# Fetching one tile of rows in 32 with one-hot products on TensorE

**Profile.** One profiled execution on the slowest core, in us unless ns is written; L12 is line 12 of the kernel. 1 busy time (PEld: TensorE's weight loads), 2 busy tenths in 40 slices (PEclk: granted clock), 3 DMA queues, 4 the chain that ended last, 5 costly groups with the idle time before them and its releaser, 6 DMA issues.

```text
span 540.6 us, 10831 instructions
## 1 busy us (share of the span) xinstructions
PE 458.9 (85%) x3141; PEld 378.8 (70%) x3141; DVE 361.7 (67%) x1042; ACT 109.3 (20%) x286; POOL 399.2 (74%) x424
## 2 busy tenths in 40 slices
PE   6887999999987878977897788889787888777986
PEld 5775888888866667766676666777666676666865
DVE  6887878787775575575566566566656665765764
ACT  6871112121111111111111111111111111111110
POOL 7776777777777777777777777777777777777770
PEclk9989999999999998899899999899999899999889
DMA  9881221222112122122212122122222222212221
GB/s 249 268 316 50 55 62 50 63 53 63 53 49 63 53 53 62 49 53 63 53 49 63 53 53 63 50 52 63 53 53 58 53 53 63 53 50 62 53 53 29
DMA packets 25245, 38.73 MB, mean 72 GB/s; under 512 B 7213, under 2 KB 17581, under 8 KB 24853
## 3 DMA queue, kind: packets, MB, share of 16 engines
q0 software_dynamic: 13312, 27.30, 19.3%
q1 hardware_dynamic: 11925, 11.34, 6.5%
HBM read 35.13 MB, written 3.47 MB: 71 GB/s over the span
## 4 chain that ended last, share of the span: by engine, by line
POOL 56%; issue 21%; PE 12%; DVE 5%; DMA 2%; DVEq 2%; POOLq 1%; SPq 0%
POOL y_src L346 53%; PE agg_ps L832 3%; POOL y_src L332 3%; PE fc_ps L772 2%; PE agg_ps L828 2%; PE w_ps L777 2%; DVE prod L675 1%; DVE sel L564 1%; DVE prod L678 1%; DMA y_src<-x_dram,idx_sb 1%; DVEq L660 1%; DMA y_src<-y_table,idx_now 1%; POOLq L343 1%; PE flush_ps L811 1%; PE win_ps L759 1%
## 5 line engine op out<-in xcount | busy, mean ns | idle before, releaser
L346 POOL DMA_INDIRECT y_src<-y_table,idx_now x400 | 378.7, 947 | 123.6 <-issue 121.4
L828 PEld LDWEIGHTS agg_ps<-sel,prod 128*128 128x128 f32 x832 | 103.2, 191 | 142.9 <-issue 142.8
L828 PE MATMUL agg_ps<-sel,prod 128*128 128x42 f32 x832 | 107.9, 280 | 68.5 <-DVE prod L675 68.1
L672 DVE TENSOR_TENSOR prod<-w_ps,y_src 128x256 f32<-128x256 f32 x104 | 44.2, 425 | 152.8 <-DMA y_src<-y_table,idx_now 128.7
L564 DVE SCALAR_TENSOR_TENSOR sel<-win_ps,dst_rel,ea_sb 128x168 f32<-128x168 f32 x416 | 134.4, 386 | 5.9
L419 ACT ACTIVATE h_sb<-fc_ps 128x512 f32<-128x512 f32 x105 | 62.8, 598 | 351.2 <-PE fc_ps L772 351.2
L832 PE MATMUL agg_ps<-sel,prod 128*128 128x126 f32 x832 | 121.3, 290 | 0.0
L777 PE MATMUL w_ps<-c_sb,h_sb 128*128 128x128 f32 x840 | 117.5, 285 | 2.0 <-DVE out_sb L589 2.0
L772 PE MATMUL fc_ps<-len_sb,fc_sb 128*128 (+1 forms) x212 | 110.0, 601 | 0.0
L777 PEld LDWEIGHTS w_ps<-c_sb,h_sb 128*128 128x128 f32 x840 | 107.3, 200 | 2.6 <-issue 2.4
L832 PEld LDWEIGHTS agg_ps<-sel,prod 128*128 128x128 f32 x832 | 103.7, 196 | 0.0
(11 more groups left out here) (92 smaller groups left out, 159.8 us busy)
## 6 DMA issues: line engine op xcount, KB each, us to landing
y_src<-y_table,idx_now POOLq DMA_INDIRECT x400, 2.5
len_sb<-lengths_dram SPq DMA_DIRECT2D x3, 1024.0 KB, 11.9
out_dram<-out_sb SPq DMA_DIRECT2D x14, 128.0 KB, 1.9
y_table<-xn SPq DMA_DIRECT2D x6, 256.0 KB
ea_sb<-edge_at_dram SPq DMA_DIRECT2D x1, 840.0 KB, 6.5
out_sb<-x_dram SPq DMA_DIRECT2D x1, 832.0 KB, 7.9
out_sb<-x_dram SPq DMA_DIRECT2D x1, 512.0 KB, 5.0
fc_sb<-fc_w_dram SPq DMA_DIRECT2D x1, 512.0 KB, 8.5
```

The lines of the kernel that those rows point to most:

```text
L346: pool.indirect_dma_start(y_src[:, slot, t, 0:FEAT], None, y_table[:, :], bass.IndirectOffsetOnAxis(idx_now[:, slot, t:t + 1], 0),).then_i ...
L672: nc.vector.tensor_tensor(pr[:, :, :, 0, :], w[:, :, 0:2, :], y[:, :, 0:1, :].to_broadcast([P, TQ, 2, MUL]), ALU.mult)
L828: nc.tensor.matmul(agg_ps[i][:, 0:WIN], prod[:, i, t, 0, :], sel[:, i, t, 0, :], start=(t == 0), stop=(t == TQ - 1))
```

**Old kernel.**

| what | value |
|---|---|
| time, median of 3 runs | 545.52 us (543.83 to 546.67) |
| the profiled execution | 542.75 us, its span 540.6 us |
| TensorE, VectorE, GpSimd, ScalarE busy | 85%, 67%, 74%, 20% of the span |
| chain that ended last, by engine | GpSimd 56%, issue 21%, TensorE 12%, VectorE 5% |
| VectorE idle before the first product of a quad | 152.8 us, 128.7 of it ended by a gather's landing |
| gathers from `y_table` on GpSimd | first starts 26.63 us, last 527.38 us |
| GpSimd's wait for the index copy of the ninth quad | 1.33 us, ends at 48.09 us |
| TensorE's first matmul in the loop of turns | 43.48 us |
| four 128x128 fp32 activations on ScalarE | 1.28 us |
| end of the last quad's products on TensorE | 534.0 us |

**Task.**

```python
h = jnp.maximum(_layernorm(x, axis=-1), 0.0)
...
s0, s1 = _fctp(x0, x1, node_attr, W_sc0, W_sc1)
y0, y1 = _fctp(x0, x1, node_attr, W_l10, W_l11)
h = jax.nn.silu(edge_length_embedded @ W_fc1 * (1.0 / math.sqrt(N_BASIS)))
w = h @ W_fc2 * (1.0 / math.sqrt(N_HID))
x0s = y0[edge_src]
x1s = y1[edge_src]
mid0a = w1 * x0s * ea0
mid0b = w4 * jnp.einsum('eum,em->eu', x1s, ea1) * (1.0 / math.sqrt(3.0))
mid1a = (w2 * x0s)[:, :, None] * ea1[:, None, :]
mid1b = w3[:, :, None] * x1s * ea0[:, None, :]
agg = jax.ops.segment_sum(edge_features, edge_dst, num_segments=N)
...
z0, z1 = _fctp(m0, m1, node_attr, W_l20, W_l21)
out0 = c_s * s0 + c_x * z0
out1 = c_s * s1 + c_x * z1
```

**Patch.** The last tile of slot 7, one of the 32 tiles of each turn, is no longer gathered. Its 128 source numbers are loaded into all partitions (`src_sb`, one DMA a turn). For each of the 25 chunks of the table ScalarE computes |source - node number| and then Relu(1 - that), which is 1 where a source is that node and 0 elsewhere (`hot`, in six groups of 5, 4, 4, 4, 4 and 4 chunks, two buffers). TensorE multiplies each chunk's one-hot matrix by the chunk of `y_sb` and accumulates all 25 in `rows_ps`, one group in each of the first six steps of a turn, and ScalarE copies the result into the slot. The row of window places that VectorE reads from PSUM moves from the bank of `win_ps` to spare columns of the two `agg_ps` banks.

```diff
 STD_AT = 3
+HOT_CUTS = (0, 5, 9, 13, 17, 21, 25)
+HOTS = len(HOT_CUTS) - 1
+HOT_MAX = max(b - a for a, b in zip(HOT_CUTS, HOT_CUTS[1:]))
 WARM = 12
...
         y_sb = xn
+        src_sb = sb("src_sb", [P, P], i32)
+        hot = sb("hot", [P, 2, HOT_MAX * P])
         ones = sb("ones", [P, P])
...
         last_ps = [flush_ps, w_ps[0]]
-        iota_ps = win_ps[:, 0:WIN]
+        rows_ps = win_ps[:, 0:FEAT]
+        iota_ps = [a[:, NK * WIN:(NK + 1) * WIN] for a in agg_ps]
         y_ps = w_ps + agg_ps
...
             load_lengths(0)
+            sp.dma_start(src_sb[:, :], src_rows[:, 0:P]).then_inc(s_src, 16)
...
                     turn = r * TURNS + b
+                    sp.wait_ge(hot_apart, turn * HOTS + HOTS)
+                    sp.sem_inc(src_begun, 1)
+                    sp.dma_start(src_sb[:, :], src_rows[:, bass.ds((b + 1) * P, P)]).then_inc(s_src, 16)
                     sp.wait_ge(flushed, turn * 2 + 4)
...
                 slot = (j + EARLY) % SLOTS
-                for t in range(TQ):
+                for t in range(TQ if slot < SLOTS - 1 else TQ - 1):
                     pool.indirect_dma_start(
...
             clear_agg(nc.scalar, 4)
+
+            def one_hot(g, n):
+
+                act.wait_ge(hot_read, n + 1)
+                act.sem_inc(hot_begun, 1)
+                lo, hi = HOT_CUTS[g], HOT_CUTS[g + 1]
+                for c in range(lo, hi):
+                    last = nc.scalar.activation(hot[:, g % 2, (c - lo) * P:(c - lo + 1) * P], src_sb[:, :],
+                                                ACT.Abs, bias=node_neg[:, c:c + 1], scale=1.0)
+                last.then_inc(hot_apart, 1)
+                act.wait_ge(hot_apart, n + 1)
+                both = hot[:, g % 2, 0:(hi - lo) * P]
+                nc.scalar.activation(both, both, ACT.Relu, bias=1.0, scale=-1.0).then_inc(hot_made, 1)
+
+            def mapped_rows(turn):
+
+                act.wait_ge(hot_read, turn * HOTS + HOTS + 2)
+                nc.scalar.copy(y_src[:, SLOTS - 1, TQ - 1, 0:FEAT], rows_ps).then_inc(rows_mapped, 1)
+
+            act.wait_ge(s_src, 16)
+            one_hot(0, 0)
             act.wait_ge(s_rounds, 1)
...
                         stage(bass.ds((b * BODY + j + AHEAD) * TQ, TQ), (j + AHEAD) % SLOTS)
+
+                        turn = r * TURNS + b
+                        if j < HOTS - 1:
+                            one_hot(j + 1, turn * HOTS + j + 1)
+                        if j == HOTS:
+                            mapped_rows(turn)
+                        if j == BODY - 1:
+                            act.wait_ge(s_src, turn * 16 + 32)
+                            act.sem_inc(hot_begun, 1)
+                            one_hot(0, turn * HOTS + HOTS)
...
-            nc.vector.tensor_copy(iota_ps, iota).then_inc(s_iota, 1)
-            dve.wait_ge(s_iota, 1)
             dve.wait_ge(s_zero, 5)
             dve.wait_ge(s_early, EARLY)
+            dve.wait_ge(s_skip, len(GROUPS))
+            for places in iota_ps:
+                last = nc.vector.tensor_copy(places, iota)
+            last.then_inc(s_iota, 1)
+            dve.wait_ge(s_iota, 1)
...
                         dve.wait_ge(fc2_done, step + 1)
-                        dve.wait_ge(gathered[j], turn * (16 * TQ) + 16 * TQ)
+                        tiles = TQ if j < SLOTS - 1 else TQ - 1
+                        dve.wait_ge(gathered[j], turn * (16 * tiles) + 16 * tiles)
+                        if j == SLOTS - 1:
+                            dve.wait_ge(rows_mapped, turn + 2)
                         w = w_ps[i][:, :].rearrange("p (t k u) -> p t k u", t=TQ, k=4)
...
-                        build_sel((quad + 1) * TQ, (j + 1) % 2, iota_ps)
+                        build_sel((quad + 1) * TQ, (j + 1) % 2, iota_ps[1 - i])
                         for k, at in enumerate(FLUSH_AT):
...
+            def map_rows(g, turn):
+
+                pe.wait_ge(hot_made, turn * HOTS + g + 1)
+                if g == 0:
+                    pe.wait_ge(rows_mapped, turn + 1)
+                lo, hi = HOT_CUTS[g], HOT_CUTS[g + 1]
+                for c in range(lo, hi):
+                    last = nc.tensor.matmul(rows_ps, hot[:, g % 2, (c - lo) * P:(c - lo + 1) * P], y_sb[:, c, :],
+                                            start=(c == 0), stop=(c == CHUNKS - 1))
+                last.then_inc(hot_read, 1)
+
+            pe.sem_inc(hot_read, 2)
+            pe.sem_inc(rows_mapped, 1)
             pe.wait_ge(s_len, 16 * (len(LEN_CUTS) - 1))
...
                         fc1(bass.ds((b + (j + 2) // BODY) * QE, QE), (j + 2) % BODY, i)
+                        if j < HOTS:
+                            map_rows(j, r * TURNS + b)
...
             for _ in range(WARM_END):
-                last = nc.tensor.matmul(w_ps[1][:, :], ones[:, :], h_t[:, 0:4, :].rearrange("p c f -> p (c f)"),
+                last = nc.tensor.matmul(w_ps[1][:, :], ones[:, :], y_sb[:, 0:4, :].rearrange("p c f -> p (c f)"),
                                         start=True, stop=True)
...
     consts[:HID, C_FC2:C_FC2 + P] = L0_gnn_W_fc2
+    consts[:, C_NODE:C_NODE + CHUNKS] = -np.arange(NP, dtype=f).reshape(CHUNKS, P).T
     consts[:, C_IDENT:C_IDENT + P] = np.eye(P, dtype=f)
...
     src_p = padded(src, E)
+    last_tiles = src_p.reshape(TURNS, BODY * QE)[:, -P:]
+    last_tiles = np.concatenate([last_tiles, last_tiles[:1]]).reshape(-1)
     dst_p = np.concatenate([dst, np.repeat(dst[-1:], E - EDGES)])
...
         "src_idx": tiles(src_p, AHEAD * TQ),
+        "src_rows": np.broadcast_to(last_tiles, (P, last_tiles.size)),
         "dst_tiles": tiles(dst_p, TQ),
```

More of the change, by code:

```diff
@@ L70 @@
 assert SLOTS_C == 2 * PAIRS and PAIRS > TURNS
+assert HOT_CUTS[-1] == CHUNKS and HOTS < BODY - 1
 C_SELF = math.sin(math.pi / 8) / math.sqrt(MUL)
@@ L101, with edge_conv_program @@
 C_FC2 = C_ATTR + SLOTS_C
-C_COLS = C_FC2 + P
-def edge_conv_program(nc, x, consts, fc1_w, src_idx, dst_tiles, dst_quads,
+C_NODE = C_FC2 + P
+C_COLS = C_NODE + CHUNKS
+def edge_conv_program(nc, x, consts, fc1_w, src_idx, src_rows, dst_tiles, dst_quads,
                       edge_at, lengths, y_table, out):
@@ L130, in edge_conv_program @@
         fc2_sb = c_sb[:, C_FC2:C_FC2 + P]
+        node_neg = c_sb[:, C_NODE:C_NODE + CHUNKS]
         stats = sb("stats", [P, COLS, 6])
@@ L193, in edge_conv_program @@
         s_len = sem("s_len")
+        s_src = sem("s_src")
         s_ones = sem("s_ones")
@@ L228, in edge_conv_program @@
         agg_done = sem("agg_done")
+        src_begun = sem("src_begun")
+        hot_begun = sem("hot_begun")
+        hot_apart = sem("hot_apart")
+        hot_made = sem("hot_made")
+        hot_read = sem("hot_read")
+        rows_mapped = sem("rows_mapped")
         summed = sem("summed")
```

**Effect.** New time over old: 0.9745, so faster.

The changed kernel takes 531.18 us (median of 6 runs), the kernel before 543.91 us on the same chip; the ratio is 0.9745, 95% interval 0.9721 to 0.9769. The median of the other five is 530.69 us. The profiled execution took 529.94 us and spans 528.1 us, 12.5 us less than the span before.

The account below looks back on a forecast made before the run. The prediction took GpSimd's gathers to bound the loop: 545.5 - 16.3 us for 13 gathers removed + 1.2 us at the start = 530.4 us, plus 0.6 us for TensorE being late, 531 us; range 527.5 to 537.5 us.

Parts of the forecast that it names:

- GpSimd would still set the end, with a thin margin: Gather loop: GpSimd's 38.9 us a turn against TensorE's 35.7; its last gather moves from 527.4 to about 512 us.
- 35.7 us a turn: TensorE in the loop: a turn of 30.1 us plus 5.6 us for 50 added matmul instructions.
- 38.9 us: GpSimd in the loop: 31 gathers a turn at 1.256 us each.
- The slower outcomes that the forecast named, 538 and 559 us: TensorE in the loop: clock 0.96 gives 37.1 us a turn, 0.92 gives 38.8; slower than before had chance 0.05.
- the 43.5 us of the forecast: TensorE at the loop's start: from here thirteen turns end at 507.6 us if it is never idle.
- The start: ScalarE makes the first one-hots before the index copy at 41.00 us; GpSimd stalls some 2 us, charged 1.2 us.
- a stall before the change that would swallow part of it: GpSimd at the loop's start: 1 us it already waited at 48.1 us, counted against the some 2 us stall.
- The 0.6 us allowed for moments when TensorE is late: TensorE in the loop: 0.6 us added to the sum of 530.4 us, giving 531 us.
- 545.5 us: Whole kernel: the time before the change from which the forecast's sum starts.

**Why the prediction was right.**

The main cause of the gain, from 543.91 to 531.18 us, is that GpSimd, which issues one gather after another for the whole loop and sets the end of the kernel, has 13 gathers fewer to issue. Gathers start 1.25 us apart, so this is worth 16.2 us, of which a later start of the loop takes back 3 to 4 us. Putting the 13 gathers back, with all the new work on the other engines kept, took 546.98 us against 531.18 us, 15.8 us more; leaving out the new work and keeping the 31 gathers took 527.43 us. The time follows GpSimd's last gather: in six kernels whose last gather starts between 511.6 and 530.2 us the end comes 13.2 to 13.4 us behind it.

Point by point:

- That GpSimd would still set the end, with a thin margin, held. TensorE was reckoned at 35.7 us a turn and took 35.5 us (274 instructions, at 309 in 40 us), against 38.7 us for 31 gathers (reckoned at 38.9 us, with the stalls of the start shared out over the gathers). It starts the loop behind GpSimd, which has by then issued 12 gathers from the table, and gains 3.2 us a turn; it has no idle time until about 402 us of 528. Four extra products a turn on TensorE that nobody reads, 11.6 us of work in all, left the time at 531.29 us, with the end 1.0 us further behind the last gather; eight, 23.3 us of work, took 543.43 us, 12.3 us more. The spare time was therefore about 11 us.
- The clock that might have upset this did not fall in the loop: it is 1.00 in every window from 60 us on. The slower outcomes that the forecast named, 538 and 559 us at clocks of 0.96 and 0.92, did not come about. At the loop's very start it did fall: TensorE was idle for 5.06 us behind the first one-hots, began at 44.89 us and not at the 43.5 us of the forecast, and was granted 0.50 up to 48.46 us. The forecast left this out; it cost spare time and not the end.
- The start was the term that was mis-sized. It was charged with 1.2 us, and GpSimd's added stalls there are 3.85 us. The forecast had ScalarE's 2.6 us of one-hot work ahead of the first index copy, and a stall before the change that would swallow part of it. In the trace the copy moved by 3.73 us, from 41.00 to 44.73 us: 2.3 us of one-hots, 0.6 us of handing over, and 1.48 us in which ScalarE stood idle ahead of them although their source numbers had been asked for at 8.1 us, less 0.7 us by which ScalarE reached this point earlier. The reason was not tried by itself, but code and traces agree on it: the one-hots wait for their buffer to be free, and TensorE signals this for the first time only when VectorE has read the last products made ahead of the loop. In both kernels, with the index copy second and with it first, the one-hots start 0.22 us after that reading ends, and with the copy first the profile names this signal as what they waited for. And the stall that should have swallowed 1 us was still there, 1.02 us, for the next index copy came late too. With the index copy put ahead of the first one-hots the stall of 4.50 us was gone and the kernel took 527.02 us.
- The 0.6 us allowed for moments when TensorE is late were not spent. With the index copy first the kernel takes 527.02 us, with 31 gathers and without any one-hot work 527.43 us: beyond the start, the work on TensorE and ScalarE costs nothing that the runs can resolve.
- The total agreed partly by luck. From the 543.91 us that the kernel before took beside the changed one, 16.2 us less 3.85 us leave 531.5 us; the forecast began at 545.5 us, and these 1.6 us too much and the unspent 0.6 us made up for most of the 2.65 us missing from the start.

The trap in this case is the profile after. TensorE is busy for 96% of the span, GpSimd for 73%, and the chain that ended last is 65% TensorE. The Trainium skill, page "Perfetto Trace Analysis", section "Identifying the Most-Contended Engine", calls the engine of highest occupancy the most contended and the one to work on first, and would have TensorE's headroom judged by its share of the peak arithmetic and by the busy share of its weight loads. The weight loads are busy for 85% here, still more than GpSimd's 73%. The runs decide otherwise: taking 53 us of busy time off TensorE gained no more than moving one index copy. GpSimd's 73% is a full queue, since 0.30 us between two gathers counts as idle: 0.947 us of every 1.25 us is 76%. And the chain, followed back from the end, turns at about 375 us onto TensorE, which worked there without a pause but on a backlog that it had time to clear.

**What to carry to other kernels.**

A producer that issues without a pause and a consumer that works off a backlog are both "never idle", and neither busy shares nor the chain tells which one sets the end. Follow the producer's last item: if the end keeps its distance to it from kernel to kernel, the producer sets it, and extra work on the consumer (here four products a turn) shows how much is spare. When work is given to an idle engine ahead of a loop, look at what that engine does next for the bottleneck; here the order of two items on ScalarE was worth 3 to 4 us of the 16.

**What the runs showed of the hardware.**

TensorE's granted clock was steadier with more work. Before the change it was 1.00 while TensorE was never idle, and 0.91 to 0.96 in five of the nine windows of 40 us from 140 to 500 us, in which it was idle for 5 to 7 us; the other four show 1.00, three of them with 8.0 us idle, so idle time alone does not say which. After it, the clock is 1.00 in each window from 60 us on, also where 2 us in 40 were idle. With the new work taken out again and 31 gathers kept, it was 0.95 to 0.97 in four of eleven windows; with the new work and all 32 gathers, 0.96 in one. After 5.06 us without a matmul, at the start of the loop, the changed kernel was granted 0.50 for 3.6 us, and eight matmuls of the edge weights took 2.07 us; before the change, behind 1.96 us without a matmul, they took 1.15 us at a granted 1.00. In a dip of the kernel before, at 343 us, the same eight took 1.92 us, against 1.06 us at the upper of the clock's two levels (2.4 GHz). The Trainium skill, page "TensorE: Matmul & The Clock Gate", Part 1, has the throttled state as the default, which activity releases; the traces agree in the direction: 1.00 wherever a window of 40 us had no idle time, 0.50 behind 5.06 us of idle time. The dips show no cost in the kernel before, as GpSimd set its end: in the window with 0.91 it is busy for 30.25 us of 40, as in those with 1.00.

The gathers were not slowed by the added work: 947 ns each and 0.30 us apart, beside a ScalarE busy for 50% of the span and a TensorE busy for 96%, as beside 20% and 85%.
